# Eight 64x64 matrix exponentials laid on both halves of the partitions, with the polynomials and the weight rounding at other steps

## What was changed

The eight matrices stand as two groups of four: group `g` in partitions `64g` to `64g+63`. Every tile of the exponential is 128 partitions by four matrices, where it was 64 by eight. A set of products alternates between the two diagonal quadrants of TensorE's array. Transposes become products with a unit matrix. The second polynomial's end and the third go to step 30, the last addition to step 31, the transposition to 32; the first squaring has both of its halves at step 33, and the others two steps each, up to step 63 as before. GpSimd starts on the attention's weights and the six units when the first squaring is done. `UT` stands on both halves too, so its product is issued twice. `Ab` and `bU` are loaded by two transfers each.

```diff
-SQ0 = 32
+SQ0 = 33
+NQ = NB // 2
+def halves_at(k):
+    if k == SQ0:
+        return ((0, 0), (0, 1))
+    return (((k - SQ0 + 1) // 2, (k - SQ0 + 1) % 2),) if SQ0 < k < SQ0 + 2 * NSQ - 1 else ()
...
-        Ab = sb("Ab", [D, NB, D], F32, a)
+        Ab = sb("Ab", [128, NQ, D], F32, a)
...
+        def view(b):
+            return b[:, 0:NQ * D].rearrange('p (b j) -> p b j', b=NQ)
...
-            sp.dma_start(Ab[:], up_d.rearrange("b i j -> i b j")).then_inc(S["up_in"], 16)
+            for g in range(2):
+                sp.dma_start(Ab[g * D:(g + 1) * D], up_d[g * NQ:(g + 1) * NQ].rearrange("b i j -> i b j")).then_inc(S["up_in"], 16)
...
+            pool.wait_ge(S["sq_ready"], 2)
             pool.wait_ge(S["ld_wq"], 64)
             pool.tensor_copy(wqh[:, 0:2, :], wqr[:, 0:2, :]).then_inc(S["wq_split"], 1)
...
-                if k == 31:
+                if k == 32:
                     act.wait_ge(S["expm_ps"], PS_RT)
-                    act.activation(RT[:], bank[4][0:D].rearrange("p (b j) -> p b j", b=NB), ACT.Copy)\
+                    act.activation(RT[:], view(bank[4]), ACT.Copy)\
...
                     poly(2, Bk).then_inc(S["expm_dve"], 1)
                     link(poly(1, L))
+                if k == 30:
                     v.wait_ge(S["expm_ps"], PS_H1)
-                    v.tensor_tensor(L[:], L[:], view8(bank[2]), ALU.add).then_inc(S["expm_dve"], 1)
+                    v.tensor_tensor(L[:], L[:], view(bank[2]), ALU.add).then_inc(S["expm_dve"], 1)
                     link(poly(0, RR))
-                if k == 30:
+                if k == 31:
                     v.wait_ge(S["expm_ps"], PS_H2)
...
-                flag = bc(fsb[:, :, t:t + 1].bitcast(mybir.dt.int32), [D, NB, D])
+                flag = bc(fsb[:, :, t:t + 1].bitcast(mybir.dt.int32), [128, NQ, D])
                 for dst, src in ((RR, bank[2]), (RT, bank[3])):
-                    v.copy_predicated(dst[:], flag, view8(src)).then_inc(S["sq_ready"], 1)
+                    v.copy_predicated(dst[:], flag, view(src)).then_inc(S["sq_ready"], 1)
...
-                if SQ0 < j < SQ0 + 2 * NSQ and (j - SQ0) % 2:
-                    square((j - SQ0) // 2)
+                for t, half in halves_at(j):
+                    if half:
+                        square(t)
...
-                if k == 29:
+                if k == 30:
                     pe.wait_ge(S["expm_dve"], B2_DONE)
                     pe.wait_ge(S["expm_act"], A4_DONE)
                     products(bank[2], A4, Bk, S["expm_ps"])
+                if k == 31:
                     pe.wait_ge(S["expm_dve"], H1_DONE)
                     products(bank[3], A4, L, S["expm_ps"])
-                if k == 31:
+                if k == 32:
                     pe.wait_ge(S["expm_dve"], R_DONE)
...
+                    turned(bank[4], RR)
+                for t, half in halves_at(k):
...
+            def turned(dst, tile):
+                for b in range(NQ):
+                    for g in range(2):
+                        p = slice(g * D, (g + 1) * D)
+                        last = mm(dst[p, b * D:(b + 1) * D], tile[p, b, :], ident[p, p], start=True, stop=True)
+                last.then_inc(S["expm_ps"], 1)
             def products(dst, lhsT, rhs, done):
-                for b in range(NB):
-                    last = mm(dst[0:D, b * D:(b + 1) * D], lhsT[:, b, :], rhs[:, b, :], start=True, stop=True)
+                for b in range(NQ):
+                    for g in range(2):
+                        p = slice(g * D, (g + 1) * D)
+                        last = mm(dst[p, b * D:(b + 1) * D], lhsT[p, b, :], rhs[p, b, :], start=True, stop=True)
                 last.then_inc(done, 1)
...
-            mm(bank[7][0:D, 0:C], Cm[:], QT[:], start=True, stop=True).then_inc(S["p_U"], 1)
+            mm(bank[7][0:D, 0:C], Cm[:], QT[:], start=True, stop=True)
+            mm(bank[7][D:128, 0:C], Cm[:], QT[:], start=True, stop=True).then_inc(S["p_U"], 1)
...
-                mm(rot_bank(b)[0:D, 0:C], RT[:, b, :], UT[:], start=True, stop=True).then_inc(S["p_rot"], 1)
+                p = slice(b // NQ * D, (b // NQ + 1) * D)
+                mm(rot_bank(b)[0:D, 0:C], RT[p, b % NQ, :], UT[p, :], start=True, stop=True).then_inc(S["p_rot"], 1)
```

More of the change, by code:

```diff
@@ L69 @@
 SKEW_DONE, ROWSUM_DONE, FLAGS_DONE, SCALED_DONE, B2_DONE, H1_DONE, R_DONE = range(1, 8)
-UP_DONE, DIAG_DONE = range(1, 3)
+UP_DONE, DIAG_DONE = 1, 3
 def vf_step(piece):
@@ L172, in build @@
         Cm = sb("Cm", [D, D], F32, a)
-        UT = sb("UT", [D, C], F32, a)
+        UT = sb("UT", [128, C], F32, a)
         sT = sb("sT", [CH + 1, NCH, NB], F32, a)
@@ L181, in build @@
         vf = sb("vf", [NB, D * D], F32, a)
-        bUs = sb("bUs", [D, D], F32, a)
-        Ab = sb("Ab", [D, NB, D], F32, a)
[L184 to L198, removed]
+        bUs = sb("bUs", [128, D], F32, a)
+        I2 = sb("I2", [128, D], F32, a)
+        Ab = sb("Ab", [128, NQ, D], F32, a)
+        A2 = sb("A2", [128, NQ, D], F32, a)
+        A3 = sb("A3", [128, NQ, D], F32, a)
+        A4 = sb("A4", [128, NQ, D], F32, a)
+        Bk = sb("Bk", [128, NQ, D], F32, a)
+        RR = sb("RR", [128, NQ, D], F32, a)
+        space = sb("space", [D, 1472], F32, a)
+        RT = sb("RT", [128, NQ, D], F32, a)
+        L = sb("L", [128, NQ, D], F32, a)
+        rs = sb("rs", [128, NQ], F32, a)
+        nrm = sb("nrm", [NQ, 2, 2], F32, a)
+        pw = sb("pw", [NQ, 2, NSQ], F32, a)
+        fs = sb("fs", [NQ, 2, NSQ + 1], F32, a)
+        fq = sb("fq", [NQ, 2, NSQ], F32, a)
+        dg = sb("dg", [NQ, 2, NQ, NSQ + 1], F32, a)
+        fsb = sb("fsb", [128, NQ, NSQ + 1], F32, a)
+        spare = sb("spare", [D, 2917], F32, a)
         Gs = sb("Gs", [D, NB, C], F32, a)
@@ L431, in _ @@
                 load_wt(n)
-            sp.dma_start(bUs[:], bU).then_inc(S["ld_bU"], 16)
+            for g in range(2):
+                sp.dma_start(bUs[g * D:(g + 1) * D], bU).then_inc(S["ld_bU"], 16)
             sp.dma_start(xin[:], x[0].rearrange("(t p) c -> p t c", p=128)).then_inc(S["ld_x"], 16)
@@ L717, in _ @@
             link(pool.memset(modt[:], 0.0))
+            link(pool.tensor_tensor(I2[:], ident[:, 0:D], ident[:, D:128], ALU.add))
             link(pool.tensor_scalar(halved[:], ident[0:D, 0:D], 0.5, None, ALU.mult))
@@ L769, in _ @@
                 split_unit(n, n)
-            pool.wait_ge(S["up_in"], 32)
-            pool.wait_ge(S["ld_bU"], 16)
-            pool.tensor_tensor(Ab[:], Ab[:], bc(bUs[:].unsqueeze(1), [D, NB, D]), ALU.add).then_inc(S["expm_pool"], 1)
+            pool.wait_ge(S["up_in"], 48)
+            pool.wait_ge(S["ld_bU"], 32)
+            pool.tensor_tensor(Ab[:], Ab[:], bc(bUs[:].unsqueeze(1), [128, NQ, D]), ALU.add).then_inc(S["expm_pool"], 1)
             pool.wait_ge(S["expm_dve"], FLAGS_DONE)
-            pool.tensor_tensor(dg[:], bc(ident[0:NB, 0:NB].unsqueeze(2), [NB, NB, NSQ + 1]),
-                               bc(fs[:].unsqueeze(1), [NB, NB, NSQ + 1]), ALU.mult).then_inc(S["expm_pool"], 1)
+            for g in range(2):
+                pool.tensor_tensor(dg[:, g], bc(ident[0:NQ, 0:NQ].unsqueeze(2), [NQ, NQ, NSQ + 1]),
+                                   bc(fs[:, g].unsqueeze(1), [NQ, NQ, NSQ + 1]), ALU.mult).then_inc(S["expm_pool"], 1)
+            pool.wait_ge(S["sq_ready"], 2)
             pool.wait_ge(S["ld_wq"], 64)
@@ L790, in _ @@
             pool.wait_ge(S["sq_ready"], 2 * NSQ)
-            pool.tensor_tensor(RT[:], RT[:], bc(ident[0:D, 0:D].unsqueeze(1), [D, NB, D]), ALU.subtract).then_inc(S["rotm"], 1)
+            pool.tensor_tensor(RT[:], RT[:], bc(I2[:].unsqueeze(1), [128, NQ, D]), ALU.subtract).then_inc(S["rotm"], 1)
             pool.wait_ge(S["vec_out"], 32)
@@ L948, in side @@
                     act.wait_ge(S["expm_ps"], PS_FS)
-                    act.activation(fsb[:], bank[4][0:D, 0:NB * (NSQ + 1)].rearrange("p (b t) -> p b t", b=NB),
+                    act.activation(fsb[:], bank[4][:, 0:NQ * (NSQ + 1)].rearrange("p (b t) -> p b t", b=NQ),
                                    ACT.Copy).then_inc(S["expm_act"], 1)
@@ L952, in side @@
                     act.wait_ge(S["expm_ps"], PS_A2)
-                    act.activation(A2[:], bank[2][0:D].rearrange("p (b j) -> p b j", b=NB), ACT.Copy, scale=-1.0)\
+                    act.activation(A2[:], view(bank[2]), ACT.Copy, scale=-1.0)\
                         .then_inc(S["expm_act"], 1)
@@ L956, in side @@
                     act.wait_ge(S["expm_ps"], PS_A3)
-                    act.activation(A3[:], bank[3][0:D].rearrange("p (b j) -> p b j", b=NB), ACT.Copy)\
+                    act.activation(A3[:], view(bank[3]), ACT.Copy)\
                         .then_inc(S["expm_act"], 1)
                     act.wait_ge(S["expm_ps"], PS_A4)
-                    act.activation(A4[:], bank[4][0:D].rearrange("p (b j) -> p b j", b=NB), ACT.Copy)\
+                    act.activation(A4[:], view(bank[4]), ACT.Copy)\
                         .then_inc(S["expm_act"], 1)
```

(43 more changed lines are left out.)

## What the kernel has to compute

```python
def _rotation(cond, W, b):                    # D = 64, eight sequences
    v = jax.nn.silu(cond) @ W.T + b
    iu, ju = jnp.triu_indices(D, k=1)
    A = jnp.zeros((cond.shape[0], D, D), dtype=v.dtype)
    A = A.at[:, iu, ju].set(v).at[:, ju, iu].set(-v)
    return expm(A)
U, _ = jnp.linalg.qr(P)                       # P: 288 x 64
R = _rotation(cond, W, b)
z = jnp.einsum('btn,nd->btd', x, U)           # x: 8 x 512 x 288
z_rot = jnp.einsum('btd,bde->bte', z, R)
x_rot = x + jnp.einsum('btd,nd->btn', z_rot - z, U)
...
# then one block on x_rot: adaLN modulation, attention with 16 heads,
# and a mixture of 4 experts (two for each token), all in float32
```

## Where the time went without the edit

| what | value |
|---|---|
| median of 3 runs | 1719.15 us (1716.35 to 1725.22) |
| profiled execution: its time, its span | 1727.58 us, 1725.6 us |
| mean granted clock of TensorE | 0.941 of full speed |
| busy share: PE, DVE, ACT, POOL | 88%, 56%, 44%, 31% of the span |
| chain that ended last: PE's share, of it the experts' line 1907 | 30%, 12% |
| line 1817, the products of the squarings alone: 512 records, mean 314 ns | 31.5 + 31.4 us busy |
| line 1250, the copies under a mask: 32 of them, mean 715 and 698 ns | 11.4 + 11.2 us busy |
| line 1985, attention's products on strips of 32 columns: 1024 records, mean 664 ns | 157.9 us busy |

### Profiler output for the unedited kernel

The page is one execution under the profiler, slowest core; times in us unless marked ns, Lnnn a source line. Parts: engine busy times, 40 slices in busy tenths (PEclk is TensorE's granted clock), DMA queues, the critical chain, the costliest instruction groups (busy, mean ns, idle before and its releaser), DMA issues. The chain is left out here.

```text
span 1725.6 us, 25992 instructions
## 1 busy us (share of the span) xinstructions
PE 1522.0 (88%) x8319; PEld 1007.7 (58%) x8319; DVE 971.5 (56%) x2450; ACT 761.2 (44%) x1435; POOL 527.2 (31%) x615
## 2 busy tenths in 40 slices
PE   7759986898989999899998998728999999999996
PEld 2348853334444354444544444327999999989986
DVE  4476634777787778778677765322334343333432
ACT  2111112376555566556565655203444444444443
POOL 2160022414232734535263414550313122131321
PEclk9999998799999899999999998658999999999998
DMA  5530003343433647445363623547877778687675
GB/s 133 148 118 3 1 8 108 114 139 105 125 101 104 228 113 250 117 162 189 103 224 106 223 84 135 182 176 303 290 238 257 260 232 290 214 286 247 237 252 169
DMA packets 156150, 292.23 MB, mean 169 GB/s; under 512 B 28037, under 2 KB 132997, under 8 KB 148742
## 3 DMA queue, kind: packets, MB, share of 16 engines
q1 hardware_dynamic: 135726, 238.15, 41.8%
q0 software_dynamic: 20320, 52.80, 10.2%
HBM read 195.61 MB, written 94.88 MB: 168 GB/s over the span
## 5 line engine op out<-in xcount | busy, mean ns | idle before, releaser
L1362 DVE TENSOR_REDUCE mx<-ringR 128x1 f32<-128x512 f32 x512 | 343.4, 683 | 85.9 <-PE ringR L1959 84.3
L1046 ACT ACTIVATE PT<-ringS 128x512 f32<-128x512 f32 x512 | 295.4, 596 | 186.0 <-PE ringS L1971 155.9
L1698 DVE TENSOR_TENSOR Gl<-GF,Gh 128x512 fp32r<-128x512 f32 (+1 forms) x171 | 110.7, 650 | 281.9 <-ACT Gh L1171 281.7
L906 POOL DMA_INDIRECT out_y<-et,xg x70 | 118.2, 1689 | 440.1 <-DVE et L1716 414.1
L1959 PE MATMUL ringR<-Ks,Qs 108*128 108x512 bf16 x512 | 209.4, 411 | 46.6 <-DVE mx L1362 32.2
L1907 PE MATMUL ringS<-xn,wt 128*128 128x512 f32 (+1 forms) x1026 | 249.2, 379 | 1.4 <-DVE xn L1689 1.4
L1166 ACT ACTIVATE GF<-ringS,b1s 128x512 f32<-128x512 f32 (+1 forms) x171 | 111.9, 655 | 291.1 <-PE ringS L1909 289.4
L1971 PE MATMUL ringS<-Qs,Ks 111*128 111x512 bf16 x512 | 202.4, 402 | 2.4 <-ACT PT L1046 2.4
L1907 PEld LDWEIGHTS ringS<-xn,wt 128*128 128x128 f32 x1026 | 180.6, 191 | 30.3 <-DVE xn L1689 1.8
L1959 PEld LDWEIGHTS ringR<-Ks,Qs 108*128 108x128 bf16 x512 | 55.1, 108 | 181.9 <-DVE mx L1362 113.2
L1985 PE MATMUL bankO<-PT,Va 128*32 128x512 f32 x1024 | 157.9, 664 | 1.6 <-issue 0.8
(11 more groups left out here) (396 smaller groups left out, 2704.3 us busy)
## 6 DMA issues: line engine op xcount, KB each, us to landing
wt<-split_scratch SPq DMA_DIRECT2D x57, 1824.0 KB, 11.8
split_scratch<-rec SPq DMA_DIRECT2D x36, 608.0 KB, 5.6
Qs<-qk_scratch SPq DMA_DIRECT2D x192, 72.0 KB
qk_scratch<-prt SPq DMA_DIRECT2D x96, 126.0 KB
xr<-slot_scratch SPq DMA_DIRECT2D x16, 704.0 KB, 5.6
xg<-slot_scratch SPq DMA_DIRECT2D x16, 592.0 KB, 4.0
Ks<-qk_scratch SPq DMA_DIRECT2D x32, 216.0 KB
raw<-in_w SPq DMA_DIRECT2D x36, 144.0 KB
```

What stands on the lines that cost most here:

```text
L906: pool.indirect_dma_start(out=out.rearrange("b t c -> (b t) c"), out_offset=bass.IndirectOffsetOnAxis(ap=xg[:, u, m, PI - XW:PI - XW + 1]. ...
L1046: act.activation(PT[:, h % 2, kt, :], shifted_bank(4 * h + kt), ACT.Exp, scale=SCALE)\
L1362: v.tensor_reduce(mx[:, q, s, t:t + 1], R[t % 2][:], AX.X, ALU.max, negate=True).then_inc(S["smax"], 1)
```

## Timing with the edit

New time over old: 0.9902, so faster.

The kernel takes 1704.56 us (median of 5 runs, 1703.76 to 1708.94) against 1719.15 us (5 runs, 1716.35 to 1725.22). The ratio is 0.9902, with a 95% interval of 0.9881 to 0.9924; the quotient of the two medians, 0.9915, lies inside it. The profiled execution took 1708.12 us, with a span of 1705.7 us.

What follows compares the result with a forecast made beforehand. The prediction took latency to bound the chain of 64 steps, with no engine full, and throughput what follows; -7 - 3 - 6 + 10.5 - 9 + 1 = -13.5 us gave 1705.5 us, range 1697 to 1713 us.

Steps and rivals of the forecast that it cites:

- The halved work and the dealing ahead of the squarings: Exponential's steps before the squarings: polynomials on 128 partitions 7 us less, other small steps about 3 us less.
- the absence of the rounding there: Steps 25 to 28: GpSimd's subtraction, which holds up VectorE, leaves these steps; 6 us taken off early.
- late price of 10.5 us: Squaring steps, equally tight: the rounding now runs beside them; 10.5 us charged for all of it.
- the squarings: 15 pairs of squaring steps: halved copies and overlapping products make steps nearly bare, 0.6 us a pair, 9 us less.
- the doubled product: The product for UT, now issued twice: adds 1 us.
- the sum of -13.5 us: Whole kernel: -7 - 3 - 6 + 10.5 - 9 + 1 = -13.5 us.
- My rule: Chain of 64 steps: whatever VectorE adds to a step beyond its idle 0.8 us lengthens the program.
- The guess that the quadrants overlap: Squarings: products on two quadrants should overlap as the attention's strip products do, 1024 records of 664 ns in 157.9 us.
- The price of 0.1 us for each change of quadrant: Squarings, without overlap: TensorE pays about 0.1 us per change, a pair 7.6 us, kernel near 1737 us; slower 0.07.
- The polynomials: VectorE in step 29, 13.09 us: half the elements, 5.1 us there and 1.2 us more next step, 7 us less.
- The other small steps: The exponential's small steps other than the polynomials: about 3 us less.
- the rest of the program keeps the gain: What follows the chain is bound by throughput, so it should keep the gain of 13.5 us.

## Looking back

### Why the prediction was right

The forecast was 1705.5 us and the kernel took 1704.56. The main cause of the gain is that the eight matrices fill all 128 partitions, so that VectorE's instructions have half the elements and TensorE's products run two at a time: the products for `z` begin 16.2 us sooner (221.10 us instead of 237.29), in a stage where every step waits for these engines in turn. With the rounding of the weights put back to its early place, so that only the layout and the dealing of the polynomials over three steps differ from the kernel before, they begin 16.0 us sooner: the steps up to and with the first squaring take 5.8 us less, and those from there to `z` 10.6 us less, about two thirds of it.

The signs and the mechanisms of the sum were right, but that it came out so near is in part luck. The halved work and the dealing ahead of the squarings were forecast at -10 us and gave 5.8; the absence of the rounding there was forecast at -6 us and gave 12.8; its late price of 10.5 us was 12.9; the squarings gave 10.6 us where 9 was forecast, and the doubled product cost nothing where 1 us was. At `z` the sum of -13.5 us was 2.7 us short of the 16.2 measured; that the medians differ by 14.6 us only, which is within the spread of the runs, brings the forecast nearer still.

**The squarings, forecast at -9 us.** They gave 10.6 us. A pair of steps fell from 6.10 us to 5.42, just two bare steps of 2.71. A set of products takes 1.12 us instead of 1.97, and a copy 0.43 us instead of 0.71. No single one of these is what paid: with only the products as long as before a pair lasted 5.57 us, with only the copies at least as long as before 5.53, and with both 6.38. Long copies let the products begin late, and long products that begin late stand in the way of the next step's own: in the kernel before, the first set of a pair begins 0.58 us after TensorE is free and ends 0.7 us after VectorE has written `X` for the next step, while after the change it ends 0.5 us ahead of that. Either one short leaves room for the other. I had put the gain down to both without seeing that either would nearly do. My rule that whatever VectorE adds to a step beyond its idle 0.8 us lengthens the program was too strict as well: copies of 1.57 us lengthened a pair by only 0.11 us. VectorE idles a second time in a bare step, for 0.47 us until ScalarE's `sc` is there, and makes up part of the delay there.

The guess that the quadrants overlap, taken from the attention's strips (1024 records of 664 ns in 157.9 us busy), held: one record lasts as long as before (317 ns on average, 314 before), yet 16 of them take 1.12 us where they took 1.97, and 1.60 us when each quadrant's products are issued together instead of in turn. The price of 0.1 us for each change of quadrant, which would have made the kernel slower and which no run shows, isn't there. The Trainium skill says the same of the overlap in "TensorEngine Tiling (Array Packing)", section "Key Properties": "Different tiles can execute LdWeights and Matmul in parallel"; this trace agrees, with 1.12 us for the work that took 1.97.

**The polynomials, forecast at -7 us for two steps, with step 29 at 5.1 us.** Step 29 took 5.01 us instead of 13.09, and steps 29 to 33 gave 8.5 us. But this holds the absence of the rounding too, which the forecast had priced apart: with the rounding back at its early place step 29 took 6.61 us, and steps 29 to 33 20.49 us, so that the layout and the dealing gave 4.4 us of the 8.5 and the absence of the rounding the other 4.2. With all three polynomials put back into one step, on the new layout, steps 29 to 32 took 1.9 us more, and step 33, which holds the first squaring and no polynomial, gave 0.5 us. So the half length itself is worth some 2 us, an estimate from these differences; the rows say somewhat more, as one polynomial lasts 2.48 us before, where GpSimd is idle, and 1.58 after, three times 0.9 us.

**The other small steps, forecast at -3 us.** With the rounding at its early place, steps 23 to 28 took 1.4 us less than before, so this term was too large.

**The rounding, forecast at -6 us early and +10.5 us late.** That it would only be moved was right; both sizes were low. With the rounding at its early place, steps 25 to 28 lasted 8.6 us longer than without (19.51 us against 10.93), and steps 29 to 33 another 4.2 us; beside the squarings it costs 12.9 us. With the rounding put back to its early place alone, the products for `z` began at 221.26 us, against 221.10: moving it is worth nothing. VectorE's steps are equally tight in both places, by these two prices, and an instruction of VectorE with two operands that meets GpSimd's subtraction takes about as long as that one: 3.61 us beside 3.82, and 2.11 beside 1.99. The Trainium skill's "GPSIMD Engine Reference", section "Specifications", has the mechanism: GpSimd shares its interfaces to the on-chip memory with VectorE, and contends there with instructions that read two operands from it. The trace agrees, as the reciprocal beside the same subtraction took its usual 0.15 us.

**The doubled product for `UT`, forecast at +1 us.** It cost 0.02 us: the stretch from the end of the squarings to `z` lasts 8.65 us instead of 8.63. The two products fill different halves of the columns and start 0.01 us apart, as the timeline of TensorE after shows (the first of each one's two records):

```profile
219.94 0.74 PE L1890 MATMUL bankO<-QT,Cm 64*64 64x288 f32 x1
...
219.95 0.74 PE L1891 MATMUL bankO<-QT,Cm 64*64 64x288 f32 x1
```

This is the overlap that the prediction counted on for the squarings and forgot here.

**That the rest of the program keeps the gain.** The steps up to `z` gave 16.2 us and the medians differ by 14.6; the interval of the ratio, 0.9881 to 0.9924, is 13 to 20 us of the time before, so it holds both. A loss of a few us further on can't be told from noise.

### What to carry to other kernels

In a chain that runs from engine to engine, ask of side work which engine it delays and when, not how busy that engine is: here shortening the products and the copies together was worth 0.68 us for each squaring, and either alone over 0.5, since each hides in the other's slack. Work that holds up a neighbour cost the same in two places where the neighbour was equally tight, 12.8 and 12.9 us; moving it should pay only to a place where that engine waits for something else, which no run here shows. When two parts of a change act on the same steps, take one of them away before crediting the other: half of what looked like shorter polynomials was the rounding that had gone. Before charging for a doubled product, see whether it lies on another part of the array: there it can be free.

### What wasn't expected of the hardware

Through the whole factorisation TensorE runs at its lower level, 1.2 GHz, before and after the change, although the granted clock in the profile is given as 1.00 there. The durations tell: after the change 16 records of products take 1.12 us; with each set of products issued twice, 32 records take 1.98 us where the granted clock is given as 0.50, and 1.15 us where it is given as 1.00 after that. The two records that read out the row take 0.68 or 0.69 us in the steps of both kernels, and 0.69 us in that run at 0.50. The products for `z` last 5.38 us in both kernels, and 2.79 us in that run, where the clock was at its upper level, 2.4 GHz. In that run TensorE was busy for 11.19 of 11.23 us from 154.81 to 166.04 us, and the clock rose at about 170 us. Twice the products then made the stage shorter: a pair of steps fell from 5.57 us to 4.62, and `z` began at 215.27 us instead of 221.10. The clock was back at the lower level for parts of what followed, so that this isn't shown to be a gain for the whole kernel: the ratios, 0.9890 (0.9857 to 0.9923) and 0.9902 (0.9881 to 0.9924), don't differ.

The Trainium skill's "TensorE: Matmul & The Clock Gate", section "What's actually happening", says that the array's clock is gated to 1.2 GHz by default and passes at 2.4 GHz when it has been busy; the run with the products issued twice agrees as to the two levels, by a set of products at 1.98 us and then at 1.15.
